# Two joined edits in a fused transformer kernel: one-hot products fetch the tokens of two experts, and self attention takes masked keys straight from the bank and its values through DRAM

## The chip, the cores and the metric

One core of one Trainium2 chip runs the whole program. The metric is the device time of one execution in microseconds (us), from the start to the end of the program, as the median of several runs. TensorE (PE) does the matrix products and transposes, VectorE (DVE), ScalarE (ACT) and GpSimd (POOL) the elementwise work, and SyncE (SP) issues nearly all DMAs. All engines share SBUF; PE writes into eight PSUM banks of 128 x 512 floats, `bank[0]` to `bank[7]`.

## The reference, cut to what matters

The input `x` is 32 x 32 x 128 (1024 tokens of width 128), the context 32 x 257 x 128. Six layers follow each other, each with a residual:

```python
x = x + _L0_xattn_ref(_layernorm(x), ctx, ctx, mask, ...)   # stage b: cross attention, one head
x = x + _L0_attn_ref(_layernorm(x), w_qkv, b_qkv, w_proj, b_proj)   # stage c: self attention, 16 heads of 8, 32 tokens
x = x + _L0_ffn_ref(_layernorm(x), ...)                     # stage d: 8 experts of 512, all tokens through each
x = x + _L1_xattn_ref(_layernorm(x), ctx, ctx, mask, ...)   # stage e: cross attention, 16 heads
x = x + _L1_attn_ref(_layernorm(x), qK, qV, kK, kV, ...)    # stage f: pattern attention, causal self attention, pattern ffn
x = x + _L1_ffn_ref(_layernorm(x), router_w, ...)           # stage g: 8 gated experts, capacity 256 tokens each

# self attention in c and f, per batch of 32 tokens and per head of width 8
attn = softmax(q @ k.T * 8 ** -0.5)        # f: with a causal mask
out  = attn @ v                            # then w_proj (c) or pattern attention p (f)

# stage g
for e in range(8):
    tok, slot = nonzero(top_ids == e, size=256, fill_value=(N, 0))
    xin = x_pad[tok]
    y = (xin @ W[e]) * silu(xin @ V[e]) @ W_out[e]
    out = out.at[tok].add(y * w)
```

All arithmetic is in float32. Where a product is made of rounded parts, each operand is split into a high and a low part (type fp32r) and three products are added.

## The kernel before, in words

The 1024 tokens are held as `TILES` = 8 tiles of 128 (4 batches of 32 tokens each), in `GROUPS` = 2 groups of 4 tiles; `group_bank(g, k)` is `bank[4 * g + k]`. Each engine runs one instruction list written by hand, in order, and engines wait for each other on counting semaphores (`nth("c_h", 2)` is the second count of the semaphore `h` in stage c). Buffers and banks are reused from stage to stage, so some waits stand for a buffer that must be free.

**Self attention (stages c and f).** The 128 channels are seen as `HG` = 4 groups of 32 rows with `HPG` = 4 heads of 8 rows in each. For each tile, 16 products of 32 rows give the scores of 4 heads at once; for that the keys are copied four times with all but one head set to zero (`k_heads`, 128 x 2048 per group). In the kernel before ACT takes keys out of the bank into `kT` (L1555, L1557), and DVE (two of eight tiles) and POOL (six) build `k_heads` from it (L579). PE makes the scores of both groups (L867), DVE finds the maximum of each row and subtracts it (L911, L912, four times per group), ACT takes the exponentials (L936), POOL adds them up in two halvings (L606, L607), DVE finishes the sums and inverts them (L922, L923), and POOL spreads the inverses over the heads (L623). The values are made in spread form: ACT copies each token column four times (`act_v_in`, L613), PE multiplies 32 blocks per group by the value weights (L878) and DVE masks them into `v_heads` (L917). PE turns the exponentials (L886), ACT copies them out (L941), PE forms the averages (L895) and turns the inverses (L901), ACT copies those out (L945), DVE multiplies (L926), in stage c ACT adds the value bias (L1619), and PE applies the projection (L1151 in c, L1390 in f). In c, `pool_add_row` (L575) adds the projection's bias to `x`. After either stage DVE adds the result to `x` for both groups, and only then starts the layer norm of group 0 (L815, L822, L825), whose inverse root POOL takes (L569) and which DVE applies (L838). Stage d follows c; in f the pattern attention and the pattern ffn follow.

**Experts (stage g).** Experts 0 and 1 (`DENSE` = 2) run over all tokens (`gated_up`, `gated_down` at L1467, `dve_accumulate` at L994). The other six each take at most 256 tokens in `SLOTS` = 2 blocks of 128 slots. DVE works out for each token and each choice a row of the DRAM tensor `slot_x` (`token_slots`), and POOL writes the normed rows `hx` (width `ROW` = 136: 128 channels and 8 weights) there with 16 indirect DMAs (L805), while PE still works on the dense experts. After these DMAs it splits the weights of experts 2 and 3 into high and low parts (L633, L635). SP waits for all 16 (L554) and loads the rows of the six experts into `slot_in` with one DMA of 816 KB; behind it on its queue stand the output weights of expert 3 and the weights of expert 4. Then for each slot expert i: `turn_slots` (L1479) transposes the slots, ACT and DVE split them (L1763, L2163), `slots_up` multiplies (L1492), ACT and DVE apply the gate (L1768, L2168), `slots_down` (L1508), and `combine` (L1520) adds the result to its tokens by a one-hot product, whose matrix DVE makes by comparison (`onehot`, L2158).

## Time and profile before

| | us |
|---|---|
| median of 3 runs | 534.17 |
| lowest and highest of them | 533.83, 537.1 |
| the profiled execution | 533.73 |
| its span, first to last instruction | 531.9 |
| PE busy in the span | 433.9 (82%) |
| DVE busy | 374.0 (70%) |
| ACT busy | 291.0 (55%) |
| POOL busy | 230.7 (43%) |

The share of busy time is an average over all stages. Stage c takes about 45 to 91 us of the span, stage f about 351 to 450 with the causal self attention at 379 to 413, and stage g the rest, with the slot experts from 494 us. Beside the busy times the profile has the chain of waits that ended last, followed back from the last instruction, and a timeline of each engine; times in both are us from the span's start. The clock that was granted to TensorE is given as a share of full speed, 1.00 or 0.50 (2.4 or 1.2 GHz) or a mean of the two.

### The profile page before, as it was taken

To read this page: it belongs to the slowest core of one execution; us is meant where nothing else is said; L and a number is where in the kernel's file an instruction comes from. 1 tells how busy PE (TensorE), PEld (TensorE's weight loads), DVE (VectorE), ACT (ScalarE), POOL (GpSimd) and SP (SyncE) were. 2 spreads that over 40 slices of the span, in tenths; PEclk is the share of its full clock that TensorE was granted. 3 is DMA by queue.
4 is the path that set the end of the run, shared out by engine and by line. 5 is a ranking of instruction groups with operands and counts; after the bars stand their busy time and mean duration, and the time that the engine had idled before them with its cause. 6 is when DMAs were issued, how large, how long until landed. Compare 5 with 4: busy or idle time off the path is not lost.

```text
span 531.9 us, 12157 instructions
## 1 busy us (share of the span) xinstructions
PE 433.9 (82%) x4302; PEld 331.0 (62%) x4302; DVE 374.0 (70%) x1177; ACT 291.0 (55%) x773; POOL 230.7 (43%) x337
## 2 busy tenths in 40 slices
PE   4997783999999993799999999855868386991796
PEld 4664682867888873467666666533568356781684
DVE  5587757497979768399988889866385665852363
ACT  2563643597678732477877887825753353230232
POOL 4695843136154231455665565420256201068230
PEclk9999797799999998799999999987799889697799
DMA  9935300005222220011110030000001000064221
GB/s 241 278 82 136 93 23 1 0 4 158 81 90 88 91 86 0 2 41 41 43 41 4 37 99 3 2 1 1 1 2 43 0 0 2 0 214 142 78 71 41
DMA packets 36625, 31.40 MB, mean 59 GB/s; under 512 B 4353, under 2 KB 32485, under 8 KB 36576
## 3 DMA queue, kind: packets, MB, share of 16 engines
q1 hardware_dynamic: 35344, 29.74, 19.2%
q0 software_dynamic: 512, 0.81, 0.4%
q8 instruction: 30, 0.49, 0.4%
q10 hardware_dynamic: 720, 0.20, 0.2%
q14 instruction: 19, 0.16, 0.1%
HBM read 28.51 MB, written 2.54 MB: 58 GB/s over the span
## 4 chain that ended last, share of the span: by engine, by line
PE 42%; DVE 15%; POOL 13%; issue 13%; ACT 12%; DMA 3%; POOLq 0%; SPq 0%; DVEq 0%; ACTq 0%
PE bank L1188 6%; PE bank L409 4%; ACT r L1679 3%; ACT r L1641 3%; PE bank L1297 2%; POOL rstd L569 2%; PE bank L1520 2%; PE bank L1492 2%; POOL slot_x L805 2%; POOL r L747 2%; PE bank L1268 2%; PE bank L878 2%; ACT r L1713 2%; DVE h L838 2%; DVE r L912 2%
## 5 line engine op out<-in xcount | busy, mean ns | idle before, releaser
L1679 ACT ACTIVATE r<-r,e_min 128x257 f32<-128x257 f32 x128 | 63.3, 498 | 4.9 <-DVE e_min L2011 4.8
L409 PE MATMUL bank<-parts 128*128 128x512 f32 x240 | 62.1, 413 | 0.9 <-ACT r L1641 0.7
L409 PEld LDWEIGHTS bank<-parts 128*128 128x128 f32 x240 | 46.8, 199 | 13.8 <-ACT r L1641 2.6
L1641 ACT ACTIVATE r<-bank,b_now 128x512 f32<-128x512 f32 x64 | 44.4, 696 | 15.6 <-PE bank L409 15.5
L569 POOL TENSOR_TENSOR rstd<-var_eps,minus_half 128x4 f32<-128x4 f32 (+1 forms) x14 | 16.9, 1208 | 74.6 <-DVE var_eps L825 56.0
L2011 DVE CUSTOM_DVE_ANT_0 r<-bank,r 128x257 f32<-128x257 f32 x128 | 46.8, 422 | 1.9 <-PE bank L1284 1.0
L747 POOL TENSOR_SCALAR r<-r 128x257 f32<-128x257 int32 x32 | 35.8, 1118 | 0.0
L1297 PE MATMUL bank<-ident,r 128*128 128x128 f32 x256 | 34.4, 279 | 0.0
L764 POOL TENSOR_TENSOR aT<-e_inv,same_q 128x128 f32<-128x128 f32 x32 | 12.8, 399 | 46.4 <-DVE e_inv L2018 46.4
L633 POOL CAST parts<-w 128x512 fp32r<-128x512 f32 x16 | 11.5, 716 | 47.4 <-PE bank L409 18.2
L847 PE MATMUL bank<-ident,h 128*128 128x128 f32 x40 | 10.2, 403 | 25.9 <-DVE h L838 25.8
L1297 PEld LDWEIGHTS bank<-ident,r 128*128 128x128 f32 x256 | 28.7, 144 | 0.5
L1555 ACT ACTIVATE hT<-bank 128x512 f32<-128x512 f32 x14 | 8.5, 607 | 35.2 <-PE bank L847 31.9
L2020 DVE COPY r<-bank 128x512 f32<-128x512 f32 x32 | 21.7, 679 | 5.8 <-PE bank L1297 5.1
L1284 PE MATMUL bank<-r 32*128 32x257 f32 x256 | 22.9, 427 | 2.5 <-DVE e_min L2011 2.4
L1268 PEld LDWEIGHTS bank<-w_e,r 128*128 128x128 f32 x128 | 16.9, 191 | 12.8 <-POOL r L751 11.0
L805 POOL DMA_INDIRECT slot_x<-r,target_u x16 | 16.1, 1008 | 19.9 <-DVE target_u L2148 15.3
L847 PEld LDWEIGHTS bank<-ident,h 128*128 128x128 f32 x40 | 6.6, 202 | 28.7 <-DVE h L838 22.7
L1679 ACT ACTIVATION_READ_ACCUMULATOR r<-r,e_min 128x1 f32 x128 | 24.1, 188 | 0.0
L579 POOL TENSOR_TENSOR r<-kT,head_mask 128x512 f32<-128x512 f32 x12 | 13.4, 1149 | 24.6 <-ACT kT L1555 24.6
L1673 ACT ACTIVATE kT<-bank 128x256 f32<-128x256 f32 x32 | 12.2, 383 | 21.0 <-PE bank L1268 21.0
L1268 PE MATMUL bank<-w_e,r 128*128 128x128 f32 x128 | 22.6, 299 | 1.3 <-POOL r L751 0.8
(409 smaller groups left out, 1254.2 us busy)
## 6 DMA issues: line engine op xcount, KB each, us to landing
r<-in_mask_Bx1x1xS_ik SPq DMA_DIRECT2D x8, 514.0 KB, 3.8
r<-in_ctx SPq DMA_DIRECT2D x8, 512.0 KB, 7.4
w<-in_L_ffn_w SPq DMA_DIRECT2D x16, 256.0 KB, 3.8
r<-token_weights SPq DMA_DIRECT2D x8, 512.0 KB, 4.4
ctxT<-slot_rows SPq DMA_DIRECT2D x6, 512.0 KB
r<-in_mask_BxSxS_ik SPq DMA_DIRECT2D x2, 514.0 KB, 6.3
w<-in_L_ffn_W SPq DMA_DIRECT2D x8, 128.0 KB, 2.4
w<-in_L_ffn_V SPq DMA_DIRECT2D x8, 128.0 KB, 3.4
```

What stands on the lines that cost most here:

```text
L409: i = nc.tensor.matmul(out, w1_part(slot, w)[:, cols_].bitcast(fp32r), gx(x_part(a), g).bitcast(fp32r), start=n == 0, stop=n == 2)
L569: nc.gpsimd.tensor_tensor(rstd[:, 0:n, sl], var_eps[:, 0:n, sl], mh, ALU.pow).then_inc(sem(ph + "_rstd"), 1)
L747: nc.gpsimd.tensor_scalar(e_keep[:, b, 0:NK], e_mask[slot][:, b, :], 0, 0.0, ALU.is_equal, ALU.is_equal)
L805: nc.gpsimd.indirect_dma_start(slot_x, bass.IndirectOffsetOnAxis(target_u[:, at:at + 1], 0), hx[:, t, :], None, bounds_check=(NE - DENSE) ...
L1188: i = nc.tensor.matmul(bank[4 + g][:, :], w2_part(slot, w)[:, c, :].bitcast(fp32r), d_hidden(slot, a, c, g).bitcast(fp32r), start=c == 0 a ...
L1268: i = nc.tensor.matmul(bank[4][:, c * D:(c + 1) * D], e_ctx[:, b, c * P:(c + 1) * P], w_e[:, 2, :], start=True, stop=True)
L1284: nc.tensor.matmul(bank[g][:, 0:NK], e_q[rows, b, :], e_k[rows, b, 0:NK], start=True, stop=True, tile_position=(g * NQ, 0)).then_inc(sem(" ...
L1297: i = nc.tensor.transpose(bank[5 + c][:, g * P:(g + 1) * P], e_probs[b][:, g, c * P:(c + 1) * P], ident[:, :])
L1641: nc.scalar.activation(hidden(slot)[:, c, g * GW:(g + 1) * GW], bank[n % 4][:, :], ACT.Gelu, bias=b1_now[:, slot, c:c + 1]).then_inc(sem(" ...
L1679: i = nc.scalar.activation(e_probs[b][:, g, :], e_probs[b][:, g, :], ACT.Exp, bias=e_min[:, n:n + 1], scale=-1.0, accum_out=e_sum[:, n:n + 1])
L2011: i = nc.vector.tensor_tensor_reduce(out=e_probs[b][:, g, :], in0=bank[g][:, 0:NK], in1=e_add[:, b, 0:NK], scale=1.0, scalar=3e38, op0=ALU ...
L2020: nc.vector.tensor_copy(e_probsT[b % 2][:, 1, :, :], bank[6][:, :].rearrange("p (g n) -> p g n", g=HG)).then_inc(sem("e_pT_v"), 1)
```

## The change

**Edit A, experts 2 and 3 (`PICKED` = 2, `STORED` = 4).** Their slots no longer go through `slot_x`. ACT copies `hx` as a rounded high part into `row_parts`, DVE adds the low part (`rows_low`), DVE compares each token's slot number with a row of 0 to 255 (`tokens_of`, eight comparisons of 128 x 256 per expert), and PE multiplies (`pick`, 16 products of 128 x 272 per expert). DVE adds the two halves of the result into `slot_in` (`picked_out`). The 16 indirect DMAs stay, with targets for experts 4 to 7 only, and so does the load, which now brings four experts. ACT and POOL share the split of the weights of experts 2 and 3: ACT between the dense experts, POOL in between the indirect DMAs. `onehot(0)` moves from ahead of the slot loop into it.

```diff
+            def pick(i):
+                pe.wait_ge(sem("g_hidden"), 4 * DENSE)
+                pe.wait_ge(*nth("g_patterns", i + 1))
+                pe.wait_ge(*nth("g_x_res", 2))
+                for k in range(SLOTS):
+                    for t in range(TILES):
+                        n = nc.tensor.matmul(bank[2 * i + k][:, 0:2 * ROW], token_onehot[i][:, t, k * P:(k + 1) * P].bitcast(fp32r),
+                                             row_parts[:, t, :].bitcast(fp32r), start=t == 0, stop=t == TILES - 1)
+                n.then_inc(sem("g_av"), 1)
...
             def turn_slots(i):
+                if i < PICKED:
+                    pe.wait_ge(*nth("g_normed", i + 1))
+                elif i == PICKED:
+                    pe.wait_ge(*nth("g_rows_loaded1", 16))
                 if i == 0:
-                    pe.wait_ge(*nth("g_rows_loaded1", 16))
                     pe.wait_ge(*nth("g_acc", 2 * DENSE - 1))
...
             for t in range(TILES):                                  # POOL
+                if t == 2 or t == 5:
+                    picked_w1_low(DENSE if t == 2 else DENSE + 1)
                 for k in range(2):
...
-            gated_hidden(1, 1, range(4))                            # DVE
+            gated_hidden(1, 1, range(2))
+            rows_low()
+            gated_hidden(1, 1, range(2, 4))
+            tokens_of(0)
             dve_accumulate(v, "g", 0)
-            onehot(0)
+            tokens_of(1)
             dve_accumulate(v, "g", 1)
+            for i in range(PICKED):
+                picked_out(i)
             slots_low(0)
             for i in range(NE - DENSE):
                 slots_hidden(i)
-                if i:
-                    onehot(i)
+                onehot(i)
...
             for e in range(DENSE):                                  # ACT
                 ...
+                if e == 0:
+                    a_.wait_ge(sem("g_target"), 1)
+                    nc.scalar.activation(row_parts[:, :, 0:ROW].bitcast(fp32r), hx, ACT.Copy).then_inc(sem("g_x_res"), 1)
+                picked_w1_high(DENSE + e)
```

**Edit B, self attention in c and f.** `k_heads` is written straight from the bank: per group ACT does the first two tiles (`act_keys`) and DVE the other two (`dve_keys`), four instructions of 128 x 256 each, with scale and bias per head. `kT`, `act_v_in`, the 64 wide value products, the masking on DVE and the bias on ACT go. The values are made per token (four products per group, `pe_values`), ACT copies them out, and SP stores them to DRAM and reads them back as 32-element pieces (128 bytes) into the right place of `v_heads`, which POOL has cleared (`pool_clear_v`, 128 x 2048 per group). POOL adds up the exponentials of group 0 only; DVE reduces those of group 1 directly. The group order on PE and ACT is interleaved, the projection's bias with the value bias in it is made on PE, and the layer norm of group 0 after c and e starts before `x` of group 1 is added. POOL's split of the first expert weights (L633, L635) moves behind its part of the attention.

```diff
+            def spread_values(ph):                                  # SP
+                for g in range(GROUPS):
+                    sp.wait_ge(*nth(ph + "_v", g + 1))
+                    rows = values_by_token[g * GW:(g + 1) * GW, :]
+                    sp.dma_start(rows.rearrange("(j p) n -> p j n", j=TPG), v_tokens(g).rearrange("p (j n) -> p j n", j=TPG)).then_inc(sem(ph + "_v_stored"), 16)
+                    sp.wait_ge(*nth(ph + "_v_stored", 16 * (g + 1)))
+                    sp.wait_ge(*nth(ph + "_cleared", g + 1))
+                    for h_ in range(HPG):
+                        dst = v_heads(g)[h_ * NQ:(h_ + 1) * NQ, :, :, h_ * NQ:(h_ + 1) * NQ].rearrange("p j b n -> p (j b) n")
+                        sp.dma_start(dst, rows.rearrange("(m k) (h n) -> k m h n", k=NQ, h=HPG)[:, :, h_, :]).then_inc(sem(f"{ph}_v_heads{g}"), 16)
...
+        def pe_rest_of_attention(pe, ph):
+            pe.wait_ge(*nth(ph + "_v", GROUPS))
+            pe_turn_probs(pe, ph, 0)
+            pe_head_averages(pe, ph, 0)
+            pe_turn_probs(pe, ph, 1)
+            pe_turn_inverse(pe, ph, 0)
+            pe_head_averages(pe, ph, 1)
+            pe_turn_inverse(pe, ph, 1)
...
+            c_turn(0)                                               # PE, stage c
+            pe_horner(1)
+            c_keys_queries(0)
...
+            pe_horner(2)
+            pe_head_scores(pe, "c", 0, False)
+            c_turn(1)
+            c_keys_queries(1)
+            c_values(0)
+            pe_head_scores(pe, "c", 1, False)
+            c_values(1)
+            pe_rest_of_attention(pe, "c")
...
+        def act_rest_of_attention(a_, ph):
+            for a in range(HG):
+                act_turned(a_, ph, 0, a)
+                act_exp(a_, ph, 1, a)
+            for j in range(TPG):
+                act_turned(a_, ph, 1, j)
...
+            dve_normalise(v, "c", 1, x)
+            dve_keys(v, "c", 0, group_bank(0, 0))
             horner(2, 6)
...
                     nc.vector.tensor_tensor(d, s, head_max[...], ALU.subtract).then_inc(sem(ph + "_shifted"), 1)
+                    if g == 0 and a == 1:
+                        dve_keys(v, ph, 1, late_keys)
...
-            v.wait_ge(*nth("c_x", GROUPS))
-            for g in range(GROUPS):
+                v.wait_ge(*nth("c_x", g + 1))
                 dve_layer_norm(v, "d", g, x, twice=True)
```

## Rows read from the trace of the kernel before

**Rows 1.** The page, costliest groups: busy us, mean ns of one, idle before.
```profile
L1673 ACT ACTIVATE kT<-bank 128x256 f32<-128x256 f32 x32 | 12.2, 383 | 21.0 <-PE bank L1268 21.0
```

**Rows 2.** Chain of waits, stage c: start us, us, what.
```profile
53.69 1.91 PE bank L867 x99
...
61.15 9.50 PE bank L878 x64
70.65 3.49 PE bank L886 x32
...
80.78 2.06 PE bank L1151 x16
...
84.02 0.88 DVE stats L815 x4
...
88.96 2.47 DVE h L838 x4
```

**Rows 3.** Timeline, stage c: start us, us, engine, line, operation, idle before.
```profile
47.31 2.06 DVE L838 TENSOR_SCALAR h<-x,mean_var,rstd 128x128 f32<-128x128 f32 x4 [0.65 <-POOL rstd L569]
49.76 2.26 DVE L579 TENSOR_TENSOR r<-kT,head_mask 128x512 f32<-128x512 f32 x2
...
61.74 2.38 POOL L606 TENSOR_TENSOR h<-r 128x1024 f32<-128x1024 f32 x1 [1.93 <-ACT r L936]
...
65.61 0.69 DVE L912 TENSOR_TENSOR r<-bank,head_max 128x512 f32<-128x512 f32 x1
...
74.08 1.30 PE L895 MATMUL bank<-r 128*32 128x32 f32 x128
```

**Rows 4.** Windows: busy time of each engine, then granted clock, DMA share, GB/s.
```profile
60.00:62.00 2.00, 1.43 (x31) 1.01 (x12) 1.93 (x4) 0.97 (x2) 0.26 (x1) 0.50 0.43 134
...
389.00:392.00 3.00, 1.90 (x128) 1.58 (x128) 2.90 (x6) 1.45 (x3) 0.09 (x1) 1.00 0.02 5
```

**Rows 5.** Timeline, stages e to f.
```profile
351.91 0.69 DVE L2044 TENSOR_TENSOR x<-x,bank 128x512 f32<-128x512 f32 x1 [1.29 <-PE bank L1349]
...
397.10 0.69 DVE L912 TENSOR_TENSOR r<-bank,head_max 128x512 f32<-128x512 f32 x1
...
411.88 1.16 PE L1390 MATMUL bank<-w_aT,oT 128*128 128x128 f32 x8 [0.52 <-DVE oT L926]
```

**Rows 6.** Issues of DMAs: queue, operation, count, KB each, us to landing.
```profile
out<-x SPq DMA_DIRECT2D x2, 256.0 KB, 2.3
```

**Rows 7.** DMA queue at 28.4 to 34 us: packets, MB, share of 16 engines.
```profile
q1 hardware_dynamic: 1154, 0.25, 21.8%
```

**Rows 8.** DMA queue at 488 to 494 us: packets, MB, share of 16 engines.
```profile
q1 hardware_dynamic: 2081, 1.21, 71.7%
```

**Rows 9.** Timeline, stage d: DVE beside POOL.
```profile
112.90 3.55 DVE L1932 TENSOR_SCALAR x<-x,top_p 128x128 f32<-128x128 f32 x8
...
113.28 0.69 POOL L633 CAST parts<-w 128x512 fp32r<-128x512 f32 x1 [4.73 <-PE bank L409]
...
114.05 1.29 POOL L635 TENSOR_TENSOR parts<-w,parts 128x512 fp32r<-128x512 f32 x1
```

**Rows 10.** Timeline, stage g: the scatter, the stall and the slot experts.
```profile
466.91 1.25 POOL L805 DMA_INDIRECT slot_x<-r,target_u  x1 [15.35 <-DVE target_u L2148]
...
473.96 0.69 DVE L2132 TENSOR_TENSOR r<-bank,r 128x512 f32<-128x512 f32 x1 [0.70 <-ACT r L1754]
...
481.54 1.42 DVE L2158 TENSOR_SCALAR parts<-ctxT,iota_slot 128x1024 fp32r<-128x1024 f32 x2 [3.51 <-DMA ctxT<-slot_rows]
...
486.64 0.97 POOL L805 DMA_INDIRECT slot_x<-r,target_u  x1 [0.30 <-issue]
...
493.75 0.69 PE L1479 MATMUL bank<-ident,r 128*128 128x128 f32 x2 [13.32 <-DMA r<-slot_x]
...
495.42 2.90 PE L1492 MATMUL bank<-hT_rounded,parts 128*128 128x256 f32 x12 [0.98 <-issue]
...
509.75 1.66 PE L1492 MATMUL bank<-hT_rounded,parts 128*128 128x256 f32 x12
```

More of the change, by code:

```diff
@@ L605, in pool_sums, with pool_clear_v @@
+        def pool_clear_v(gp, ph, g):
+            nc.gpsimd.memset((r4 if g == 0 else r1)[:, TPG * 512:2 * TPG * 512], 0.0).then_inc(sem(ph + "_cleared"), 1)
+        def pool_sums(gp, ph):
+            gp.wait_ge(*nth(ph + "_exp", HG))
+            each = probs_rows(0)
             half = h[:, :, :].rearrange("p t d -> p (t d)").rearrange("p (m k) -> p m k", k=NQ // 2)
             link(gp, "g", nc.gpsimd.tensor_tensor(half, each[:, :, 0:NQ // 2], each[:, :, NQ // 2:NQ], ALU.add))
-            nc.gpsimd.tensor_tensor(quarter_sums(g), half[:, :, 0:NQ // 4], half[:, :, NQ // 4:NQ // 2], ALU.add).then_inc(sem(ph + "_sums"), 1)
@@ L609, in act_v_in @@
-        def act_v_in(a_, ph, g, src, ready):
-            a_.wait_ge(*nth(ready, g + 1))
-            for j in range(TPG):
-                tile = src[:, g * GW + j * P:g * GW + (j + 1) * P].rearrange("p (b k) -> p b k", b=BPT)
-                i = nc.scalar.activation(v_in(g)[:, j, :, :].rearrange("p b (h k) -> p b h k", h=HPG),
-                                         tile.unsqueeze(2).broadcast_to([P, BPT, HPG, NQ]), ACT.Copy)
-            i.then_inc(sem(ph + "_v_in"), 1)
+            nc.gpsimd.tensor_tensor(quarter_sums(0), half[:, :, 0:NQ // 4], half[:, :, NQ // 4:NQ // 2], ALU.add).then_inc(sem(ph + "_sums"), 1)
@@ L904, in dve_self_attention, with pe_keys, pe_values @@
-        def dve_self_attention(v, ph):
-            dve_k_heads(v, ph)
+        def pe_keys(ph, w, src, lower, upper):
+            for half, out in enumerate((lower, upper)):
+                nc.tensor.matmul(out[:, 0:2 * P], w, src[:, half * 2 * P:(half + 1) * 2 * P], start=True, stop=True).then_inc(sem(ph + "_kv_p"), 1)
+        def pe_values(ph, src, out):
+            for j in range(TPG):
+                cols_ = slice(j * P, (j + 1) * P)
+                i = nc.tensor.matmul(out[:, cols_], src[:, cols_], w_values[:, :], start=True, stop=True)
+            i.then_inc(sem(ph + "_kv_p"), 1)
@@ L1533, in _ @@
             gated_down(1, 1)
+            for i_ in range(PICKED):
+                pick(i_)
             turn_slots(0)
```

367 lines of the change are left out of this document (208 added, 159 removed).

## The prediction

> **What bounds the kernel now.** I read the chain of waits first. Its largest share is PE, but in the two self attentions and in front of the slot experts it hops between engines, so there no engine is the bound: the length of the serial path is. For c the path runs: scores of group 0 end at 53.69 + 1.91 = 55.6 us, DVE subtracts the last maximum at 65.61 + 0.69 = 66.3, PE spends 9.50 us on the spread values and 3.49 us on turning, the projection ends at 80.78 + 2.06 = 82.8, and the normed group 1 is there at 91.4 [rows 2, 3]. The windows show that PE's clock falls to 0.50 here, while in f it keeps 1.00 though PE is busy only 1.90 of 3.00 us [rows 4]. In f the same tail runs from 397.8 to 413.0 [rows 5]. In g the timeline shows PE idle for 13.32 us until the slots are loaded, and then a first slot expert at half speed, 2.90 us against 1.66 later [rows 10]. The load stands behind 16 indirect DMAs that POOL issues one by one, from 466.9 to 487.6, and 6.1 us of landing and load follow until 493.75 [rows 10]. From there to the end the slot experts are bound by PE.
>
> **Edit B in stage c.** *Front.* Today group 0's scores wait for ACT's queries of group 1. Afterwards they wait for DVE's half of the keys. DVE norms group 1 from 47.31; its four tiles took 2.06 us only because POOL was adding the bias row, which the change moves later. Eight such tiles took 3.55 beside a POOL product of 1.29 [rows 9], so one costs (3.55 - 1.29) / 8 = 0.28 and four 1.1. Four key instructions of 128 x 256 cost 0.38 each, taken from ACT's copy of that size [rows 1], 1.5 together. So DVE is done at 47.3 + 1.1 + 1.5 = 49.9 and the scores at 51.8, 3.8 us earlier. *Middle.* The eight pairs of maximum and subtraction took 66.3 - 55.6 = 10.7 us; a second key pass of 1.5 now lies between them. The scores of group 1 need the first value tile out of its bank. After the first scores PE turns group 1 (0.5), ACT copies (0.6), PE makes keys and queries (about 1.3), ACT makes its keys (1.5), queries, one exponential and the value copy (0.6 to 0.7 each): 51.8 + 5.8 = 57.6; scores at 59.5, against DVE ready at 51.8 + 5.3 + 1.5 = 58.6. The last subtraction is at about 59.5 + 5.3 = 64.8, 1.5 us earlier. ACT's first key pass, 1.5, is hidden behind DVE's; if DVE's pass were free the first scores would come 1 us earlier at most. *Tail.* From the last subtraction on remain: exponential 0.6, one copy 0.5, 16 transposes at 3.49 / 32 = 0.11, so 1.7 [rows 2], a copy 0.5, averages 1.3 [rows 3], four transposes 0.4, copy 0.6, multiply 0.7, eight projection products 1.0 (half of 2.06): 7.3, and about 1.1 for eight hand-overs, 8.4 in all. Before it was 82.8 - 66.3 = 16.5. Gain 8.1. POOL's first halving of 2.38 us [rows 3] now concerns group 0 alone and ends before DVE is free; group 1's sums cost DVE four reductions of 0.7 beside the transposes, hidden under PE's 1.7 and the copies. *Layer norm.* Group 0's statistics (0.88 and the aggregates, some 1.3) leave the path [rows 2]. Sum for c: 1.5 + 8.1 + 1.3 = 10.9.
>
> **What it gives back.** *Clock.* PE has less work and longer pauses (it rests from about 48.5 to 50, and around 57 and 64), and today's pauses already brought 0.50 [rows 4]. All of PE's tail (4.4 us) and one set of scores at half speed would cost up to 5 us; none would cost 0. I take 2.5 in c. In f the clock held with PE at 1.9 of 3.0 us busy and I take 1, with 0 and 4 as ends. *Values through DRAM.* A group's tokens go out in 512 pieces and come back in 2048 pieces of 128 bytes. A store of 256 KB took 2.3 us [rows 6]. No row has 128 byte pieces. The nearest are 0.218 x 16 x 5.6 / 1154 = 17 ns of one engine per packet of 217 bytes on average [rows 7] and 0.717 x 16 x 6 / 2081 = 33 ns for 581 bytes [rows 8]. With 16 engines a load is 2.2 to 4.2 us plus about 2 to start and land; I take 20 ns, nearer to the smaller packet, so 2.6. Value copy 0 is ready at 57.6, stored 59.9, loaded at 64.5, in time for its averages near 65.5. Copy 1 is ready near 61.5, its store queues behind the first load and lands near 65.5, its load near 70, where the tail wants it at 68.3. I charge 2 us in c and 1.5 in f (there the copy stands a little earlier against the last subtraction); the ends are 0 and 5. SP waits in line for the stores, but the weights behind it are wanted only some 30 us later. *Memsets.* POOL clears 128 x 2048 twice per stage, beside DVE's normalising. A POOL cast of 128 x 512 ran beside DVE's tiles at 0.69 us and cost them nothing, while the two-input product cost its 1.29 [rows 9]; a memset reads nothing, so I take 0 and keep four casts, 2.8 us, as upper end per stage. The Trainium skill, SBUF — State Buffer, "Who interferes with whom", says that a DVE copy in a two-port mode and a GpSimd instruction exclude each other for the whole instruction; the product agrees, the cast does not. By that rule the sum would be some 2 to 5 us higher. Net for c: 10.9 - 2.5 - 2 = 6.4.
>
> **Stage f.** Tail 413.0 - 397.8 = 15.2 against 8.4: 6.8. The layer norm after e gives the same 1.3 (the add of group 1 ended at 352.6 and statistics of both groups followed [rows 5]). The front yields nothing: scores start 1.5 us earlier, but the key pass of 1.5 and the wait for the value copy follow; I take -0.6. Gain 7.5, less 1 and 1.5: 5.0.
>
> **Edit A.** DVE's last dense gate ends at 473.96 + 0.69 = 474.7 [rows 10]. Ahead of it now stand ACT's copy of 1088 elements and a weight copy and DVE's `rows_low`, 1.4 us each, partly in today's gaps: +1. Then 16 comparisons of 128 x 256; two of 1024 took 1.42 [rows 10], 128 took 0.28 [rows 9], so 0.33 each, 5.3; accumulation of 16 tiles at 0.28, 4.4; one of POOL's two weight products in the way, 1.3 [rows 9]; four copies and four additions of 128 x 136 from the banks, 0.3 each, 2.4; the split 0.4. That is 489.5. PE's two sets of 16 products (under 0.15 us each by 1.66 / 12 [rows 10]) hide behind DVE's second comparison and accumulation. So the first slot expert starts at 489.5 instead of 495.4, 5.9 earlier, and at full clock (its pauses are now under 3 us): 1.2 more. `onehot(0)`, 1.4, comes onto the path of the second expert, where PE has 0.7 to hide it: 0.7 back. Sum 6.4. Next in line is the scatter: its 16 issues end at 487.6 plus two products of 1.3 that now stand among them, 490.3. Four experts' rows are in at about 495.5; the third slot expert wants them at 498. But expert 3's output weights and expert 4's weights queue behind that load on SP, land near 497 and are split by POOL (1.9) near 499, where they are wanted near 499. I charge 1.4, ends 0 and 4. Net 5.0.
>
> **Sum.** 6.4 + 5.0 + 5.0 = 16.4 off the profiled execution's own 533.73 gives 517.3. The median of the runs shown lies 0.4 above that execution: 517.5 (rounding).
>
> **The rivals.** *All of it stays* (0.12): full clock, values in time, no wait at expert 4. 517.5 less 3.5, 3.5 and 1.4 = 509. For it: f kept its clock today. *The values are the new wait* (0.20): at 33 ns per piece each stage's second group lands 3 us later than I charge, and the clock takes 1.5 more: 525. *Edit A frees little* (0.08): DVE's added 9 us or the weights behind the load hold the slot experts where they are, PE enters warm at best: 522. *Memsets block DVE* (0.04): 522. *The other side: slower* (0.06). One mechanism: the 128 byte pieces. Both loads of a stage lie in series on the path once they are late, 256 packets per engine and stage; the 16.4 us are gone when each stage lands 8.2 later, from 20 + 8200 / 256 = 52 ns per piece on. At 66 ns, twice the larger row, each stage loses 11.8: 541. Against it, 17 ns for packets that included 4 byte ones [rows 7]. The Trainium skill, DMA: Bandwidth & Descriptors, "Specifications", says that below 512 bytes a DMA engine reads, modifies and writes; no row here has such pieces alone, and if that doubled the price of rows 8 its result would be this rival's 541. That the change does nothing is no case here, since the wide value products and the load ahead of the slot experts do leave the path.
>
> **How the numbers follow.** Forecast as summed, 511 to 521, 0.50; the rivals as given. From 508 to 528 lie all but the slow case and the outer parts of the others, about 0.8 by weight. A difference of under 1% (5.3 us) can hardly be told from none. Faster by over 1%, below 528.8: 0.50 + 0.12 + 0.18 + 0.08 + 0.04 less 0.04 for an adding up of charges, 0.88; within 1%: 0.06; slower: 0.06.
>
> **What would show it.** In c the last subtraction near 64.8 and the projection's end near 76 to 78; in f 398 and 408 (less 6 and 1 for what came before); PE idle before L895's successor with a DMA named as releaser, if values are late; granted clock in both tails; DVE's normalising stretched beside a memset; the first slot expert 6 us after the earlier end of the dense ones and at 1.66; POOL's weight split for expert 4 as what PE waits for. The forecast is wrong if a 128 byte piece costs over 35 ns, or if the clock stays at 0.50 from c's scores through f's tail.

## The result and the profile after

The changed kernel took 527.32 us (median of four runs, 524.89 to 531.63) against 534.29 for the kernel before in the same round: ratio 0.988, 95% interval 0.984 to 0.992. It is faster, but by 7 us (1.2%) and not by the 17 that were forecast. Its profiled execution took 524.89 us (span 523.2, mean granted clock 0.922) against 533.73 (531.9, 0.923), so the two traces compared below differ by 8.8. The runs of one kernel spread with the granted clock: the changed kernel's stood at 525 to 526 with 0.922 and at 529 to 532 with 0.907 to 0.909. All medians here are of every run, all ratios of the fast runs alone, which in some kernels are fewer.

Stages c and f of the kernel after, from the timeline (start us, us, engine, line, operation, idle before and its releaser):

```profile
41.76 1.79 POOL L623 MEMSET r<- 128x2048 f32 x1
41.83 1.87 DVE L857 TENSOR_SCALAR h<-x,mean_var,rstd 128x128 f32<-128x128 f32 x2 [1.55 <-POOL rstd L592]
...
45.00 1.80 POOL L623 MEMSET r<- 128x2048 f32 x1 [1.45 <-PE bank L1138]
...
46.19 0.28 DVE L1929 BATCH_NORM_STATS2 stats<-x 128x6 f32<-128x128 f32 x1
...
66.95 0.69 DVE L954 TENSOR_TENSOR r<-bank,head_max 128x512 f32<-128x512 f32 x1
...
68.45 2.20 PE L924 MATMUL bank<-r 128*32 128x32 f32 x128 [2.49 <-ACT r L978]
...
70.58 3.23 PE L913 MATMUL bank<-ident,r 128*128 128x128 f32 x16
...
74.64 2.13 PE L924 MATMUL bank<-r 128*32 128x32 f32 x128 [0.39 <-ACT r L978]
...
78.78 1.16 PE L1215 MATMUL bank<-w_proj,oT 128*128 128x128 f32 x8 [0.52 <-DVE oT L968]
...
350.74 3.69 POOL L623 MEMSET r<- 128x2048 f32 x2
350.83 3.75 DVE L863 TENSOR_SCALAR h<-x,mean_var,rstd 128x128 f32<-128x128 f32 x4 [0.76 <-POOL rstd L592]
...
389.02 1.78 PE L902 MATMUL bank<-r,qT 32*32 32x128 f32 x115
...
392.16 0.44 PE L902 MATMUL bank<-r,qT 32*32 32x128 f32 x13 [1.36 <-issue]
392.68 0.69 DVE L953 TENSOR_REDUCE head_max<-bank 128x16 f32<-128x512 f32 x1 [2.32 <-PE bank L902]
...
397.38 0.69 DVE L954 TENSOR_TENSOR r<-bank,head_max 128x512 f32<-128x512 f32 x1
...
399.29 2.15 PE L924 MATMUL bank<-r 128*32 128x32 f32 x128 [1.45 <-ACT r L978]
...
408.41 1.16 PE L1466 MATMUL bank<-w_aT,oT 128*128 128x128 f32 x8 [0.52 <-DVE oT L968]
```

Read these lines against [rows 2, 3, 5]. In c the last subtraction ends at 67.64, 1.3 later than before (66.30), and the projection at 79.94, 2.9 earlier (82.84). The normed group 1 is turned 4.1 us earlier. In f the last subtraction ends at 398.07, 0.3 later than before (397.79), although group 1 was normed 4.1 us ahead; the projection ends at 409.57, 3.5 ahead. Four things were not in the forecast. POOL's clears stand beside normalising instructions that take as long as the clears do. (The second clear in c, at 45.00, costs nothing: beside it stand work out of the banks and the statistics of one tile, which keep their 0.28 us.) The averages take 2.13 to 2.20 us and not the 1.30 of [rows 3]. Both sets of averages stand behind the last subtraction, that of group 0 at 68.45 and 399.29, and PE turns group 1 only after it; the forecast's tail has one set. And in f the scores of group 1 break for 1.36 us after 115 of 128 products, with no releaser.

The kernel before had such breaks too, in its averages, which in both tails now run in one piece:

```profile
78.57 0.33 PE L895 MATMUL bank<-r 128*32 128x32 f32 x16 [1.52 <-issue]
...
409.56 0.33 PE L895 MATMUL bank<-r 128*32 128x32 f32 x14 [0.65 <-issue]
```

The windows show the clock (last columns: granted clock, DMA share, GB/s). In c's tail it is 0.60, where it stood at 1.00 in the kernel before, with PE busy throughout (the second fence); in f's tail it holds:

```profile
70.00:74.00 4.00, 4.00 (x63) 3.94 (x53) 1.70 (x3) 1.78 (x4) 2.13 (x6) 0.60 0.17 25
...
399.00:404.00 5.00, 4.49 (x148) 4.24 (x148) 3.12 (x6) 2.60 (x7) 2.70 (x10) 1.00 0.14 24
```

```profile
70.00:74.00 4.00, 4.00 (x38) 3.91 (x37) 3.42 (x6) 2.88 (x6) 2.25 (x6) 1.00 0.02 4
```

Stage g of the kernel after, which answers to [rows 10]:

```profile
464.34 1.25 POOL L830 DMA_INDIRECT slot_x<-r,target_u  x1 [15.35 <-DVE target_u L2270]
...
468.94 2.98 DVE L2306 TENSOR_TENSOR r_rounded<-r,r_rounded 128x1088 fp32r<-128x1088 f32 x1
469.43 1.32 POOL L823 TENSOR_TENSOR parts<-w,parts 128x512 fp32r<-128x512 f32 x1
...
477.70 4.04 DVE L2311 TENSOR_SCALAR r_rounded<-iota_row,r 128x256 fp32r<-128x256 f32 x8
...
479.18 1.29 POOL L823 TENSOR_TENSOR parts<-w,parts 128x512 fp32r<-128x512 f32 x1
...
486.40 1.67 PE L1582 MATMUL bank<-hT_rounded,parts 128*128 128x256 f32 x12 [1.02 <-issue]
...
496.26 1.69 PE L1582 MATMUL bank<-hT_rounded,parts 128*128 128x256 f32 x12 [1.02 <-POOL parts L650]
```

The first scatter is 2.6 us earlier than before, which is all that reaches g from the attentions. The first slot expert is 9.0 earlier and at full speed, 1.67 for 2.90. The third stands 31.9 us behind the first scatter, where it stood 38.1 behind it, and from there on the distance stays. Stage g gives 8.8 - 2.6 = 6.2 us.

### The profile page after: what moved, and what is told of

Read it like the earlier page. It is cut to its first block, busy times and chain, and to the rows that moved or that the text cites. A ratio compares the mean times of both kernels' runs of the same rounds, so it can differ in the third digit from the quotient of the medians.

```text
span 523.2 us, 12097 instructions
## 1 busy us (share of the span) xinstructions
PE 434.6 (83%) x4250; PEld 333.1 (64%) x4250; DVE 383.8 (73%) x1207; ACT 288.8 (55%) x776; POOL 216.5 (41%) x324
## 4 chain that ended last, share of the span: by engine, by line
PE 45%; DVE 19%; ACT 14%; issue 10%; POOL 10%; DMA 1%; POOLq 0%; SPq 0%; DVEq 0%; ACTq 0%
PE bank L1252 7%; PE bank L418 6%; ACT r L1777 3%; PE bank L1361 2%; POOL r L765 2%; ACT r L1739 2%; DVE h L863 2%; PE bank L1610 2%; PE bank L1332 2%; PE bank L924 2%; ACT r L1811 2%; PE bank L1582 2%; DVE stats L840 2%; PE bank L902 1%; POOL rstd L592 1%
## 5 line engine op out<-in xcount | busy, mean ns | idle before, releaser
L648 POOL CAST parts<-w 128x512 fp32r<-128x512 f32 x14 | 9.2, 659 | 41.5 <-PE bank L418 18.2
L1771 ACT ACTIVATE kT<-bank 128x256 f32<-128x256 f32 x32 | 12.3, 384 | 20.4 <-PE bank L1332 20.4
L2038 DVE TENSOR_TENSOR r_rounded<-r,r_rounded 128x512 fp32r<-128x512 f32 x32 | 23.2, 797 | 0.0
```

The costliest lines, as they stand in the source:

```text
L2038: nc.vector.tensor_tensor(d_hidden(slot, 1, c, g).bitcast(fp32r), hidden(slot)[:, c, g * GW:(g + 1) * GW], d_hidden(slot, 0, c, g), ALU.su ...
```

## The experiments

Ratios are to the kernel before, run on the same chip in the same round. "The late kernel" is the kernel after with late clears; most experiments stand on it. Since the runs of one kernel spread by 3 to 11 us, mostly with the clock, the ratios carry the large statements and the traces the small ones. "Averages from neighbouring columns" is the kernel after with that one edit; it mixes up the heads, so it computes another result.

| kernel | median us | ratio (95%) |
|---|---|---|
| A alone | 528.3 | 0.986 (0.983 to 0.989) |
| B alone | 535.3 | 1.000 (0.997 to 1.003) |
| B alone, late clears | 528.2 | 0.989 (0.984 to 0.994) |
| late clears (A and B) | 525.4 | 0.981 (0.975 to 0.986) |
| averages from neighbouring columns | 524.8 | 0.979 (0.975 to 0.983) |
| late, values in pieces of 8 | 538.3 | 1.007 (1.005 to 1.010) |
| late, values after the scores | 527.0 | 0.986 (0.982 to 0.991) |
| late, products on one tile | 549.6 | 1.030 (1.026 to 1.033) |
| late, products over 16 tiles | 523.5 | 0.976 (0.970 to 0.982) |
| late, weight products aside | 526.3 | 0.982 (0.977 to 0.986) |
| late, new order in g | 524.2 | 0.976 (0.970 to 0.981) |
| late, all three | 521.0 | 0.973 (0.969 to 0.977) |
| all three, weights ahead | 524.8 | 0.978 (0.973 to 0.983) |
| A alone, new order in g | 530.3 | 0.992 (0.989 to 0.994) |
| after, weights ahead | 531.0 | 0.992 (0.988 to 0.995) |

**Each edit alone.** A: the hunks of stage g. B: all the others.

> Edit A alone on the kernel before (experts 2 and 3 gather by products; the attentions stay as they were). My theory, from the rows of the kernel after: the first slot expert leads by 9.0 us there, 2.6 of which came from earlier stages, so A is worth 6.2 us, and the two edits touch different stages and add up: before - 6.2, ratio 0.988. Rival 1: A's gain leans on B (the clock PE brings into stage g, or the weights that arrive ahead); then A alone gives under 4.5 us. Rival 2, the record before the run: 5.0 us from A and 11.4 from B.

> Edit B alone (spread keys from the bank, values through DRAM in both self attentions; no gathering by products). My theory: B is worth only what reaches stage g in the kernel after, 2.6 us (ratio 0.995), because clears, strided weights and the interleaved key pass give back what the tail gains. Rival: B's gain is larger and lost to A's preparation in stage g; then B alone gives over 5 us. In the trace: h of group 1 turned in c near 87.4 against 91.5 before, last subtraction of f no earlier than before.

A alone is worth 1.4% or 7.6 us (5.9 to 9.3) by the ratio and 6.5 by the medians, which agrees with the 6.2 from the traces and is more than the forecast's 5.0. B alone is worth nothing on the median. Its twelve runs fall apart by the clock: 530 us in the three at 0.908 to 0.913, 534 to 537 in the nine at 0.89 to 0.906. So neither the 2.6 us of the theory nor the over 5 of the rival fits: where the clock is good B gives about 4 us, where not, nothing.

**Late clears.** POOL clears after DVE's first key pass:

```diff
-            gp.wait_ge(*nth("b_max", TILES))
-            pool_clear_v(gp, "c", 0)
             gp.wait_ge(sem("b_av"), TILES)
-            pool_clear_v(gp, "c", 1)
             pool_rstd(gp, "c", 1, 1)
...
+            gp.wait_ge(*nth("c_k_heads_v", 1))
+            for g in range(GROUPS):
+                pool_clear_v(gp, "c", g)
             pool_sums(gp, "c")
```

and the same in f.

> The kernel after, with POOL's four clears of the spread values moved from beside DVE's normalising to after DVE's first pass of spread keys (near 52.5 us in c, 382 us in f), still ahead of the loads. Theory (a clear on POOL locks DVE out, 1.87 against 0.60 us for two tiles in c and 3.75 against 1.11 for four in f): the normalise instructions return to 0.60 and 1.11, c's chain comes 1.3 us earlier and f's 2.6, sum -3.0 to -3.9 us, if DVE's maxima and subtractions, which read the banks, are not locked out in their turn. Rival 1 (my prediction's value: a clear costs DVE nothing, the stretch has another cause): 0. Rival 2: the clears lock DVE wherever they stand: then maxima and subtractions stretch by up to 3.6 us per stage and the gain is 0 or negative.

Timeline of the late kernel, c and then f:

```profile
40.94 0.60 DVE L858 TENSOR_SCALAR h<-x,mean_var,rstd 128x128 f32<-128x128 f32 x2 [1.55 <-POOL rstd L592]
...
56.54 3.55 POOL L623 MEMSET r<- 128x2048 f32 x2
...
57.94 0.68 DVE L954 TENSOR_REDUCE head_max<-bank 128x16 f32<-128x512 f32 x1
58.66 0.69 DVE L955 TENSOR_TENSOR r<-bank,head_max 128x512 f32<-128x512 f32 x1
...
64.60 0.69 DVE L955 TENSOR_TENSOR r<-bank,head_max 128x512 f32<-128x512 f32 x1
...
348.71 1.12 DVE L864 TENSOR_SCALAR h<-x,mean_var,rstd 128x128 f32<-128x128 f32 x4 [0.76 <-POOL rstd L592]
```

The normalising is back at 0.60 and 1.12 us. Beside the moved clears the maxima and subtractions, which read the banks, keep their 0.68 and 0.69, so the second rival (a lock wherever they stand) falls. c's last subtraction ends at 65.29 in place of 67.64, and f's at 393.1 in place of 398.1; the span fell from 523.2 to 518.0. Not all of these 5.2 us are the clears'. The late kernel stood 0.9 earlier before any clear (40.94 for 41.83), and c's turning of group 1 took 1.97 for 3.23, at a granted clock of 1.00 for 0.60. In the normalising the clears cost 1.27 and 2.63 us, 3.9 in all, which is what was expected; the two ratios differ by 0.7% or 3.7 us, though their intervals overlap. The low clock in c's tail is no part of the order either: the kernel "after, weights ahead", whose instructions for PE are those of the kernel after, turned group 1 in 1.97. On B alone the late clears give 1.1%:

> Edit B alone with late clears. Edit B alone came out at 1.000 of before (about 530 us in runs at clock 0.91, 535 at 0.89). Theory 1 (the clears cost 3 to 4 us, and the clock costs the rest of B's gain whatever the clears do): 3.5 us below B alone, ratio 0.993. Theory 2 (the clears' lock also brought the pauses in which the clock was lost): runs at 0.89 disappear and the ratio is 0.985 or less, as the kernel with both edits and late clears has 0.981 against 0.986 for A alone.

It came out at 0.989, between the two theories. Three of its six runs still stood low, at 0.898 to 0.904, where eight of the twelve of B alone had been at 0.890 to 0.896. So low runs come without the early clears too; whether the clears made them more frequent or lower, six runs can't say.

**The averages.**

```diff
-  v_heads(g)[:, j, b, :].rearrange("p (m a) -> p a m", a=HG)[:, a, :],
+  v_heads(g)[:, j, b, a * NQ:(a + 1) * NQ],
```

> The kernel after, but the averages take their spread values as 32 neighbouring columns instead of every fourth column. This mixes up the heads in the averages, so what is computed from there on is not the reference's; number, size and order of instructions are unchanged. Theory (the step of four columns in the weight loads makes the averages slow): the four groups of averages fall from 2.15 to 1.30 us each, on the path all four, -3.4 us, less some clock. Rival: the averages are slow for another reason (the clock, or the waits between a load and its product): they stay at 2.15 and the time stays.

```profile
68.22 1.29 PE L924 MATMUL bank<-r 128*32 128x32 f32 x128 [2.49 <-ACT r L978]
...
73.80 1.29 PE L924 MATMUL bank<-r 128*32 128x32 f32 x128 [0.34 <-ACT r L978]
```

The line and the count are the same, the time is 1.29 for 2.15 to 2.20: the step of four columns in the weights costs 0.86 us per group, 3.4 us in all, and c's normed group 1 is turned 1.7 us earlier. The ratio, 0.979 against 0.988, agrees. To have neighbouring columns and the right result the values must be spread in pieces of 8, loaded in four times as many:

```diff
-  dst = v_heads(g)[h_ * NQ:(h_ + 1) * NQ, :, :, h_ * NQ:(h_ + 1) * NQ].rearrange("p j b n -> p (j b) n")
+  dst = v_heads(g)[h_ * NQ:(h_ + 1) * NQ, :, :, :].rearrange("p j b (a h d) -> p (j b a) h d", a=HG, h=HPG)[:, :, h_, :]
```

> The kernel with late clears, with the values spread in pieces of 8 elements (32 bytes) in place of 32 (128 bytes): four times as many pieces, 8192 per group, so that the spread values lie in the old order of the heads and the averages load 32 neighbouring columns. Theory 1 (the step of the weights makes the averages slow): averages 1.30 instead of 2.15 us, as they were with neighbouring columns and a changed result. For the loads: if a piece costs one engine 20 ns whatever its size, as my prediction took it, a group's loads grow from some 2.6 to 10 us and the averages of both groups wait for them, about 4 us later per stage, total slower than with late clears by some 5 us. Rival: pieces are cheap, under 8 ns each, the loads still land ahead of the averages and the kernel gains 4 x 0.85 = 3.4 us.

```profile
62.97 5.06 SPq L508 DMA_DIRECT2D r<-values_by_token  x4
...
70.67 1.94 PE L927 MATMUL bank<-r 128*32 128x32 f32 x128 [7.07 <-DMA r<-values_by_token]
...
80.48 1.93 PE L927 MATMUL bank<-r 128*32 128x32 f32 x128 [4.57 <-DMA r<-values_by_token]
```

Now the loads set the time, c is 10.1 us longer than in the late kernel, and f again. From first issue to the averages that it releases a group's load takes 70.67 - 62.97 = 7.7 us. The averages gain little (1.94 for 2.16), since after that wait they run at a lower clock, 0.50 in the window from 68 to 72. The price of the loads in the kernel after follows with the next experiment.

**Values behind the scores.** Both value products move behind the scores of group 1, to banks 0 and 1.

> The kernel with late clears, with both value products moved behind the scores of group 1, into banks 0 and 1 once their scores are subtracted, and the two copies out of them behind the four exponentials of group 0: the scores of group 1 no longer wait for a value copy. Theory: the gap in the vector engine's maxima before group 1 (0.56 us in c) goes, and c's tail moves by that; values 0 leave 3 to 4 us later, and their loads, landing near 67 us in c, are then about 1 to 2 us late for the averages of group 0 at 66, so the whole is 0 to +2 us. Rival: the loads have over 4 us to spare; then the whole gains 0.5 to 1 us per stage.

```profile
63.49 1.94 SPq L506 DMA_DIRECT2D r<-values_by_token  x4
...
67.33 2.19 PE L923 MATMUL bank<-r 128*32 128x32 f32 x128 [3.27 <-DMA r<-values_by_token]
```

The theory held: the last subtraction in c comes 0.7 earlier (64.6), the loads are now late, and c's normed group 1 is 2.1 us later than in the late kernel. A load of 2048 pieces of 128 bytes takes 67.33 - 63.49 = 3.84 us from first issue to release. In pieces of 32 bytes it takes 7.7, so 6144 more pieces, 384 per DMA engine, cost 3.9 us, 10 ns for each small piece. The transfer records of the two traces give the price by size: 12.5 ns of one engine for a piece of 128 bytes, 8.9 for one of 32. The forecast had 20 for the first; its rows were means over mixed sizes, and the same window of the kernel before (28.4 to 34) holds pieces of 32 bytes at 7.9 ns beside pieces of 512 at 30. In the late kernel the loads of group 0 are issued at 60.50 and are there by 64.3, where the averages start at 66.09: 1.8 us to spare in c. Those of group 1 are there near 68.5, and its averages start at 71.08.

**The break in the scores.** Two kernels put small products, each of two passes, on PE ahead of f's scores. In the first all 60 go to one 32 x 32 tile of the array, ahead of f's queries; in the second 57 go over all 16 tiles, in c's pause before the layer norm.

> The kernel with late clears, with 60 small products (32 x 32 weights, 128 columns, result unused) put on the tensor engine ahead of f's queries of group 0, where it waits anyway; they take some 2 us of that wait. In the kernel after and in the one with late clears the scores of f's group 1 break after the same 115 of 128 products, for 1.36 and 1.35 us, with no releaser. Theory (a break at a fixed place of the engine's program, such as a fetch of code): it stands 120 entries earlier, that is before those scores or at their start, where the engine waits anyway; the scores run in one piece of 1.9 us, the first maximum of group 1 comes 1.0 to 1.4 us earlier, and the whole gains as much. Rival (something at that time, another engine or a transfer, holds it up): the break stays at the same time or the same product.

```profile
373.83 22.55 PE L1458 MATMUL bank<-ident 32*32 32x128 f32 x120
...
412.04 2.62 PE L903 MATMUL bank<-r,qT 32*32 32x128 f32 x123
...
414.91 0.64 PE L903 MATMUL bank<-r,qT 32*32 32x128 f32 x5 [0.26 <-issue]
```

The 120 passes took 22.55 us, 188 ns each at a granted clock of 0.58, not the 15 ns of the scores. They share one tile of the array and one place in the bank; which of the two keeps them from overlapping was not tested. So its time says nothing of the break, but its trace does: the break went from 115|13 to 123|5, neither where it was nor gone. Moving eight passes behind the scores (the kernel with the values behind) had put it to 124|4. 120 ahead and 8 later both fit, to one pass, a break every 128 passes of the program, which the second kernel tests:

> The kernel with late clears, with 57 small products (114 passes, 32 x 32 weights and 128 columns, over all 16 tiles of the array, results unused) behind c's projection, where the tensor engine waits 4.5 us for the layer norm; they should take 1.8 us there. So far the break in the scores of f's group 1 stood after 115 passes of 128, after 124 when 8 passes were moved behind the scores, and after 123 when 120 passes were put ahead. Theory (breaks stand at fixed places of the engine's program, 128 passes apart, and hurt only where passes follow each other in 15 ns): 114 passes more put it at the first pass, where the engine waits for the keys anyway; the scores of group 1 run in one piece of 1.9 us, the vector engine's gap before them falls from 2.3 to about 1.0 us and the whole gains 1.3 us. Rival (no fixed distance): the break shows up elsewhere in those scores and nothing is gained.

Here its profiled run had a low clock; the same edit in the kernel with all three shows it at full clock:

```profile
384.70 1.90 PE L904 MATMUL bank<-r,qT 32*32 32x128 f32 x128
...
386.63 0.69 DVE L955 TENSOR_REDUCE head_max<-bank 128x16 f32<-128x512 f32 x1 [0.61 <-PE bank L904]
```

One piece of 1.90, the gap 0.61 for 2.32, and from the first scores to the last subtraction 14.9 us for 16.6: 1.7 us. The break depends on where the code stands. The kept traces say more of what it is. Counted over all recorded passes of PE, the breaks of the kernel before stand at 970 and 3787, that of the kernel after at 3404, with 120 passes put ahead at 3532: divided by 128 they leave 74, 75, 76 and 76. And ahead of every such break, 17 in 14 kernels, one packet of 16 KB of the kind "instruction" starts 2.2 to 2.9 us before PE goes on, in the kernel after at 389.81 for 392.16. The place is the program's, the length is not: with the same instructions for PE the kernel "after, weights ahead" breaks there for 0.66 us. The queue of that packet in the window from 388 to 393 us (packets, MB, share):

```profile
q8 instruction: 1, 0.02, 1.2%
```

So the traces point to PE waiting for its next instructions. No run varied the fetch itself.

**Stage g.** The weight products of POOL beside DVE's accumulations, and then a new order as well:

```diff
-  if t == 2 or t == 5:
-      picked_w1_low(DENSE if t == 2 else DENSE + 1)
+  if t == 4 or t == 6:
+      gp.wait_ge(*nth("g_patterns", 1 if t == 4 else 2))
+      picked_w1_low(DENSE if t == 4 else DENSE + 1)
```

> The kernel with late clears, with POOL's two weight products for experts 2 and 3 in stage g moved among the scatters, from beside the vector engine's splitting of the rows and its second comparison to beside its accumulations (which read the banks). Theory (POOL's product locks out the vector engine's SBUF-to-SBUF work for its 1.3 us): the split falls from 2.98 to about 1.5 us, the second comparison from 4.04 to 2.67, and the first slot expert starts up to 2.8 us earlier; whole -2 to -2.8 us. Rival: the lock moves with the product and the accumulations stretch in its place: 0.

```profile
475.11 1.28 DVE L2308 TENSOR_TENSOR r_rounded<-r,r_rounded 128x1088 fp32r<-128x1088 f32 x1
...
481.53 1.26 POOL L824 TENSOR_TENSOR parts<-w,parts 128x512 fp32r<-128x512 f32 x1 [0.46 <-DVE r_rounded L2313]
```

The split takes 1.28 us for 2.98, the second comparison 2.42 for 4.04, the accumulations stay at 2.15. The lock is real, but the first slot expert comes only 0.5 us nearer to the first scatter (21.6 for 22.1): PE's output products and gathers, 3.81 and 4.27 us in a row, were as late as DVE. In the new order PE gathers expert 2 ahead of the second output products, and DVE takes its rows out ahead of the last accumulation:

```diff
+  pick(0)
   gated_down(1, 1)
-  for i_ in range(PICKED):
-      pick(i_)
   turn_slots(0)
+  pick(1)
```

> The kernel with late clears and the weight products beside the accumulations, with the order of stage g changed: on the tensor engine the products that gather expert 2 stand ahead of the second dense expert's output products, and the turning of its slots ahead of the products that gather expert 3; on the vector engine expert 2's rows are taken out ahead of the last accumulation. With the weight products aside the vector engine's chain was 3 us shorter but the tensor engine then set the time (21.6 us from the first scatter to the first slot expert, against 22.1). Theory: in the new order the first slot expert stands 19.5 to 20.5 us behind the first scatter, whole 1.5 to 2.5 us below the kernel with late clears. Rival: expert 4's weights, which are loaded behind the scattered rows, or the scatter itself, set the time of the later slot experts, so that what is gained at the first is lost by the third: 0.

> Everything together: late clears, the weight products aside, the new order in stage g and the 57 small products that move the break. If the parts add up: 3.5 us (clears) + 1.3 (break) + 1.5 to 2.5 (stage g) below the kernel after, near 520 us, ratio to before about 0.973. If the clock takes the difference, as it did in part of the runs so far, above 525.

The first slot expert stands 19.9 us behind the first scatter, as expected, and the third at 32.0 as ever. The rival holds in the traces; the ratios (0.976 for 0.981) are too wide to tell. From the kernel with all three:

```profile
479.30 1.59 PE L1589 MATMUL bank<-hT_rounded,parts 128*128 128x256 f32 x12
...
484.38 0.37 SPq L577 DMA_DIRECT2D r<-slot_x  x1
...
485.93 0.43 SPq L553 DMA_DIRECT2D w<-in_L_ffn_V  x1
...
491.38 1.69 PE L1589 MATMUL bank<-hT_rounded,parts 128*128 128x256 f32 x12 [1.57 <-POOL parts L650]
```

PE waits for POOL's split of weights that queue behind the scattered rows. On A alone the new order gives 0.992, against 0.986 for A alone and the 0.981 to 0.983 expected.

> Edit A alone with the weight products aside and the new order of stage g, and the self attentions as in the kernel before. If edit B, freed of its clears, is worth its 4 us, this is about 4 us slower than the kernel with all three; if B's gain is taken back by the clock, the two are the same within 1 us. Edit A alone stood at 0.986 of before; here 0.981 to 0.983.

```profile
500.00:505.00 5.00, 5.00 (x24) 4.61 (x25) 2.10 (x3) 0.60 (x1) 3.69 (x4) 0.71 0.16 52
```

In this window the third slot expert takes 2.93 us for 1.69, behind a wait of 1.70, and the fourth starts 2.2 us later against the first scatter than in the kernel after (38.8 for 36.7). The profiled run of A alone, one of 536 us, shows the same loss in the old order, 2.93 behind a wait of 2.82. So what costs is a pause ahead of the third expert that ends at half speed; that the new order brings it is not shown.

The two kernels with the weights loaded ahead of the rows:

```diff
   load_gated_out(DENSE, DENSE % 2)
+  for e_ in (STORED, STORED + 1):
+      sp.wait_ge(*nth("g_w1_split", 2 * (e_ - 1)))
+      load_gated(e_, e_ % 2)
   sp.wait_ge(sem("g_scattered"), 16 * 2 * TILES)
```

> All three of the last round, with the loads of experts 4's and 5's input weights put ahead of the load of the scattered rows on the queue (they stood behind it). In the last round the first slot expert came 2.2 us nearer to the first scatter (19.9 against 22.1 us), but the third stood at 32.0 behind it as before (31.9), released by POOL's split of expert 4's weights, which land near 489. Theory: the third slot expert then waits for its rows alone and stands 30.3 to 30.8 us behind the first scatter; whole 1.2 to 1.6 us below the kernel with all three, near 519. Rival: loads ahead of the rows delay the rows by as much: 0.

> The kernel after with nothing but experts 4's and 5's input weights loaded ahead of the scattered rows. There the third slot expert waited 1.02 us for the split of expert 4's weights (31.9 us behind the first scatter). Theory: the wait goes, 30.9 us, whole -1.0 us. Rival: 0, as the rows come later.

The first of the two, all three edits with the weights ahead:

```profile
490.53 0.38 SPq L581 DMA_DIRECT2D r<-slot_x  x1
...
494.41 0.62 PE L1580 MATMUL bank<-ident,r 128*128 128x128 f32 x2 [1.83 <-DMA r<-slot_x]
...
496.48 2.32 PE L1593 MATMUL bank<-hT_rounded,parts 128*128 128x256 f32 x12
```

The weights no longer hold PE, the rows do: the third expert is at 31.4 for 32.0, and slow, and the fourth where it was, 36.7. On the kernel after the second expert came 1 us later (27.3 for 26.3) and the third at 32.5. So two waits of about one length stand there, and neither move was worth making.

**The clock.** The kernel with all three and the one with the weights ahead have the same instructions for PE; only loads of g differ. Their profiled spans are 518.3 (clock 0.934) and 524.0 (0.909). They part at e's entry and in f, by 2.7 and 3.5 us, before anything differs between them. The window 220 to 225 of each:

```profile
220.00:225.00 5.00, 4.86 (x66) 3.32 (x59) 4.63 (x20) 3.27 (x13) 2.66 (x7) 1.00 0.27 92
```

```profile
220.00:225.00 5.00, 5.00 (x27) 3.71 (x23) 2.83 (x12) 1.99 (x7) 1.95 (x5) 0.51 0.10 38
```

PE is busy nearly throughout in both, with 66 matmuls against 27.

## Why the prediction was wrong

The direction was right and the time lay in the range, at its slow end. The forecast gain was 16.4 us, 8.8 came in the profiled run, 7 on the median. By stretches of the two traces:

| stretch | forecast gain | measured |
|---|---|---|
| up to c's first normalising | 0 | -0.6 |
| c, until its normed group 1 is turned | 6.4 | 4.7 |
| d and e | 0 | 1.1 |
| f, from e's last addition to the projection | 5.0 | -1.7 |
| from there to the first scatter | 0 | -0.9 |
| g | 5.0 | 6.2 |

**The step that failed is stage f**, which was to give 5.0 us and lost 1.7, by three of its terms: clears priced at nothing, a middle of -0.6 that was -4.4, and a tail of 6.8 that was 3.75. That the time still fell inside the range is partly luck: 3.5 us were charged for values that were never late, and A gave 1.2 more than its term. Step by step:

- **Memsets at 0: failed.** "A memset reads nothing, so I take 0" rested on one cast that had cost nothing in [rows 9]. Measured: 1.87 for 0.60 us in c and 3.75 for 1.12 in f, 3.9 in all. The Trainium skill, SBUF — State Buffer, "Who interferes with whom", has a DVE tensor_scalar in a two-port mode and a GpSimd instruction lock each other out for the whole instruction; by that rule the prediction had priced 2 to 5 us and set it aside. The late kernel agrees with the rule, and so do the maxima beside the moved clears, which the page exempts; the cast of [rows 9] does not. The rival of the memsets (522) named the right mechanism with too small a chance.
- **Averages at 1.3: failed twice.** The diff changed how their weights are read and I priced them by the old row: 4 x 0.86 = 3.4 us over both stages. And the tail had one set of them, where both stand behind the last subtraction: some 1.2 us more per stage. The Trainium skill, SBUF — State Buffer, "Door 1: The DMA port swizzle", says in its note on cachelines of 16 bytes that each access that crosses to a new line pays a penalty; at a step of four fp32 every element lies on its own line, and 2.15 against 1.29 agrees with a cost of that kind. The same note puts the stride that is free at 4 fp32; the measurement decides, and here that step was not free.
- **c's middle, last subtraction at 64.8: missed by 2.8** (67.64). Of these 0.6 were there before c began, and 1.5 went with the clears. From the first normalising to the last subtraction the late kernel takes 24.35 us, where the forecast comes to 23.6, so the order of keys, copies and scores was right to 0.8.
- **f's middle, -0.6: mis-sized, it was -4.4.** With the clears' 2.6 already off, the lead was 4.1. The scores were to start 1.5 us earlier still and started 0.4 later; then DVE's key pass took 1.65 and its gap 2.32, of which 1.7 went when the break was moved. I had no term for a break, though the trace of before shows two.
- **Tails at 8.4: mis-sized.** They took 12.3 us in c and 11.5 in f. The two sets of averages took 4.2 and 4.1 us of them where 1.3 stood in the sum, which is 2.9 of the 3.9 missing in c and 2.8 of the 3.1 in f. In c the turning at a clock of 0.60 adds 1.3 (3.23 for 1.97 us), and smaller things give back 0.3. Both old tails held a break, 1.52 and 0.65 us, that the new ones lack by the place of their code: that part of the gain is luck.
- **Values through DRAM, 3.5: not needed.** No averages of the kernel after wait for a DMA. A piece of 128 bytes took 12.5 ns of an engine, not 20. The chain of group 1 was forecast to land near 70 and did near 68.5 in the late kernel; the tail was to want it at 68.3 and wanted it at 71.1, so the longer tail has a share in this. The rival of slow pieces was far off. But the margin in c is 1.8 us: one step later and they are the wait.
- **Clock, 3.5: fair in sum, in other places.** The profiled pair shows 1.3 in c's turning and 1.6 in the 16 products behind f's projection (3.62 us for 2.05). It is too small for the median, since two of the changed kernel's four runs stood at 0.907 to 0.909. B alone lost its whole gain in low runs.
- **Edit A, 5.0: a little small**, 6.2 in the trace, 7.6 (5.9 to 9.3) alone. The first slot expert came 6.4 earlier against the scatter (5.9 forecast) and warm. Two locks by POOL's weight products (1.7 us, and 1.4 to 1.6) were in it, one of them priced. The wait for expert 4's weights was named with 1.4 and measured 1.02.

What made the 1.1 us in d and e and the rest of the -0.9 behind f, where nothing was changed, I can't divide; the clock differs there between the two traces.

The best version run is the one with all three, 521.0 us, ratio 0.973 (0.969 to 0.977), whose interval lies clear of that of the kernel after.

## What to carry to other kernels

When a change adds work to POOL "beside" DVE, look at what DVE runs in that stretch. Here the normalising, the split and the comparisons, all from SBUF to SBUF, took 1.3 to 2.6 us longer beside a memset or a product; work out of the banks went on, and so did the statistics. So place clears and weight products beside maxima, subtractions and accumulations. When a diff changes the access pattern of an operand, its old duration is no longer its price, even if shape and count stay. When it changes an order, write down again which instructions of each engine stand behind the last wait: a set of averages was missing there. And before moving one waiter earlier, see what the next ones wait for: a first expert 2 us earlier was worth nothing when the third stood on its own transfer.

## What was unexpected of the hardware

Passes of 32 x 32 weights on one and the same tile of the array and place of the bank took 188 ns each (120 in 22.55 us, at a granted clock of 0.58), the same passes over 16 tiles 15.6 ns (114 in 1.78 us, at 1.00), twelve times less. A run of such short passes breaks for up to 1.5 us at a place fixed to PE's program (the four counted above leave 74 to 76 when divided by 128), in all of 17 cases 2.2 to 2.9 us behind the start of a 16 KB packet of instructions. And two executions with the same instructions for PE parted by 6 us before any difference in their programs, at two places where the granted clock stayed low for longer.
